# First pass over a symmetric-pattern adjacency matrix: the mirrored tile read from its ring slot in SBUF instead of from a PSUM copy

**Profiler page.** The page is one execution under the profiler, slowest core; times in us unless marked ns, Lnnn a source line. Parts: engine busy times, 40 slices in busy tenths (PEclk is TensorE's granted clock), DMA queues, the critical chain, the costliest instruction groups (busy, mean ns, idle before and its releaser), DMA issues. The chain is left out here.

```text
span 2735.8 us, 37522 instructions
## 1 busy us (share of the span) xinstructions
PE 2469.2 (90%) x10845; PEld 1832.4 (67%) x10845; DVE 2456.7 (90%) x4300; ACT 1502.6 (55%) x2002; POOL 1529.8 (56%) x943
## 2 busy tenths in 40 slices
PE   3999999999999995689965999999999999999997
PEld 2666766666666675566644777777777777777775
DVE  7999899989989989877888989999999999999987
ACT  3433433443433431177755776766667667677665
POOL 1999798897978853277855033333333333333336
PEclk8999999999999998599987999999999999999999
DMA  6888788887888852064543977777766767677742
GB/s 227 337 336 337 295 336 323 326 335 301 336 302 322 330 193 79 4 155 130 149 127 107 368 283 253 259 259 254 260 250 244 264 249 254 247 265 260 252 178 62
DMA packets 208777, 673.40 MB, mean 246 GB/s; under 512 B 15377, under 2 KB 118881, under 8 KB 137953
## 3 DMA queue, kind: packets, MB, share of 16 engines
q1 hardware_dynamic: 204482, 669.90, 68.1%
q10 hardware_dynamic: 4128, 1.61, 0.3%
HBM read 662.51 MB, written 8.95 MB: 245 GB/s over the span
## 5 line engine op out<-in xcount | busy, mean ns | idle before, releaser
L1395 POOL TENSOR_TENSOR h<-h,cb 128x512 f32<-128x512 f32 x256 | 434.5, 1700 | 806.0 <-ACT h L1343 615.2
L548 POOL TENSOR_TENSOR accP<-accP,prod 128x512 f32<-128x512 f32 x450 | 762.4, 1694 | 70.3 <-DVE e_rows L575 11.1
L1406 DVE TENSOR_TENSOR lo<-raw,hi 128x1024 fp32r<-128x1024 f32 x512 | 654.2, 1310 | 58.4 <-ACT hi L1337 50.0
L1337 ACT ACTIVATE hi<-raw 128x1024 fp32r<-128x1024 f32 x512 | 536.7, 1059 | 265.4 <-PE bank L1550 243.1
L484 ACT ACTIVATE hi<-raw 128x1024 fp32r<-128x1024 f32 x272 | 287.6, 1060 | 546.9 <-PE bank L648 532.0
L583 DVE TENSOR_TENSOR lo<-raw,hi 128x1024 fp32r<-128x1024 f32 x272 | 514.7, 1932 | 0.0
L654 PE MATMUL bank<-raw,g 128*128 128x512 f32 x960 | 432.4, 593 | 0.0
L575 DVE CUSTOM_DVE_ANT_0 prod<-bank,raw 128x512 f32<-128x512 f32 x544 | 343.1, 685 | 84.2 <-PE bank L618 76.2
L1548 PE MATMUL bank<-hi,gH 128*128 128x512 f32 x1024 | 402.2, 393 | 12.3 <-DVE lo L1406 12.3
L1549 PE MATMUL bank<-lo,gH 128*128 128x512 f32 x1024 | 400.5, 391 | 0.0
L1550 PE MATMUL bank<-hi,gL 128*128 128x512 f32 x1024 | 400.4, 391 | 0.0
(11 more groups left out here) (211 smaller groups left out, 3872.9 us busy)
## 6 DMA issues: line engine op xcount, KB each, us to landing
raw<-adj_tiles SPq DMA_DIRECT2D x512, 1024.0 KB, 5.0
cb<-c_dram SPq DMA_DIRECT2D x256, 256.0 KB, 5.4
raw<-adj_rows SPq DMA_DIRECT2D x40, 1024.0 KB, 7.4
bt<-x SPq DMA_DIRECT2D x16, 256.0 KB, 2.8
xb_dram<-xn SPq DMA_DIRECT2D x16, 256.0 KB, 2.3
nb<-xb_dram SPq DMA_DIRECT2D x16, 256.0 KB, 5.2
out<-oT SPq DMA_DIRECT2D x16, 256.0 KB, 2.5
stage<-w ACTq DMA_DIRECT2D x2, 512.0 KB, 15.5
```

The costliest lines, as they stand in the source:

```text
L548: nc.gpsimd.tensor_tensor(acc, old, prod[:, u.n % 2, m * W:(m + 1) * W], ALU.add).then_inc(acc_step, 1)
L1337: nc.scalar.activation(hi3[:, (2 * t + h) % 4, :], raw3[:, t % RING3, h * HALF:(h + 1) * HALF], ACT.Copy).then_inc(hi3_done, 1)
L1395: nc.gpsimd.tensor_tensor(h1[:, s % 4, :], h1[:, s % 4, :], cb1[:, (s // 2) % 4, :], ALU.mult).then_inc(scaled3, 1)
L1406: nc.vector.tensor_tensor(lo3[:, slot, :], raw3[:, t % RING3, h * HALF:(h + 1) * HALF], hi3[:, slot, :].bitcast(F32), ALU.subtract).then_i ...
```

**Old kernel.**

- median of 3 runs: 2743.87 us (2741.31 to 2750.26)
- the profiled execution: 2737.6 us, span 2735.8 us
- busy over the span: PE 90%, PEld 67%, VectorE (DVE) 90%, ScalarE (ACT) 55%, GpSimd (POOL) 56%
- the first pass: from about 50 to about 1020 us of the span
- mean granted clock of TensorE: 0.966 of full speed

**Computes.**

```python
def _L0_gnn_ref(node_features, edge_features, adj, weight, bias):
    neighbor_node_features = adj @ node_features
    neighbor_edge_features = jnp.einsum('ij,ji->i', adj, edge_features)[:, None]
    support = jnp.concatenate((node_features, neighbor_node_features, neighbor_edge_features), axis=1)
    return support @ weight + bias
...
x = x + _L0_gnn_ref(_layernorm(x, axis=-1), adj, adj, ...)     # edge_features is adj itself
x = x + _L0_ffn_ref(_layernorm(x, axis=-1)[None], ...)[0]
x = x + _L1_gnn_ref(_layernorm(x, axis=-1), adj, ...)
x = x + _L1_ffn_ref(_layernorm(x, axis=-1)[None], ...)[0]
```

**Change tried.** In the 40 pairs with a tile loaded by rows, VectorE's product reads that tile from its ring slot in SBUF as its first operand. ScalarE's four 128x512 copies into PSUM for each such pair are left out, with their semaphore; the slot of the tile is loaded again once the unit's four products are done, no longer once its copies are. The transposes of the other units, their order and their waits are as before.

```diff
@@ the loads
                         old, was = tiles[t - RING1]
                         if was == "r":
-                            sp.wait_ge(rows_copied, old.reads + BPP)
+                            sp.wait_ge(product_done, 4 * old.n + 4)
@@ ScalarE
-                def copy_rows(u):
-
-                    landed(act, u.tile_r)
-                    for m in range(BPP):
-                        act.wait_ge(product_done, 4 * u.n - 4 + m + 1)
-                        if m == 3 and copied[0]:
-                            act.wait_ge(columns_copied, copied[0])
-                        nc.scalar.activation(PT[m][:], slot(u.tile_r)[:, m * W:(m + 1) * W], ACT.Copy
-                                             ).then_inc(rows_copied, 1)
...
-                    if u.tile_r is not None:
-                        copy_rows(u)
@@ VectorE, products(u)
                     landed(v, t)
+                    if u.tile_r is not None:
+                        landed(v, u.tile_r)
                     for m in range(BPP):
                         if u.tile_r is None:
                             v.wait_ge(turned, u.turns + m + 1)
+                            mirrored = PT[m][:]
                         else:
-                            v.wait_ge(rows_copied, u.reads + m + 1)
+                            mirrored = slot(u.tile_r)[:, m * W:(m + 1) * W]
                         at = u.i * BLOCKS + u.j * BPP + m
                         nc.vector.tensor_tensor_reduce(
-                            prod[:, u.n % 2, m * W:(m + 1) * W], PT[m][:], slot(t)[:, m * W:(m + 1) * W], 1.0, 0.0,
+                            prod[:, u.n % 2, m * W:(m + 1) * W], mirrored, slot(t)[:, m * W:(m + 1) * W], 1.0, 0.0,
                             ALU.mult, ALU.add, e_rows[:, at:at + 1]).then_inc(product_done, 1)
```

More of the change, by code:

```diff
@@ L365, in program @@
         turned = sem("turned")
-        rows_copied = sem("rows_copied")
         product_done = sem("product_done")
@@ L388, in __init__ @@
                 self.tile_b = self.tile_a = self.tile_r = self.pair = None
-                self.turns = self.reads = 0
+                self.turns = 0
         units = []
@@ L396, in program @@
         tiles = []
-        pairs = turns = reads = 0
+        pairs = turns = 0
         for u in units:
-            u.turns, u.reads = turns, reads
+            u.turns = turns
             u.tile_b = len(tiles)
@@ L404, in program @@
                 tiles.append((u, "r"))
-                reads += BPP
             else:
@@ L485, in split @@
                                              ACT.Copy).then_inc(hi_done, 1)
-                def copy_rows(u):
-                    landed(act, u.tile_r)
-                    for m in range(BPP):
-                        act.wait_ge(product_done, 4 * u.n - 4 + m + 1)
-                        if m == 3 and copied[0]:
-                            act.wait_ge(columns_copied, copied[0])
-                        nc.scalar.activation(PT[m][:], slot(u.tile_r)[:, m * W:(m + 1) * W], ACT.Copy
-                                             ).then_inc(rows_copied, 1)
-                copied = [0]
                 def column_sums(g):
-                    copied[0] = g + 1
                     act.wait_ge(columns_summed, g + 1)
```

**Estimate beforehand.** TensorE, full at 22.0 us per three units, bounds the first pass; VectorE would then need 22.4 to 23.2, costing 0.4 to 1.2 us in each of 40 rounds, 16 to 48, taken as 30 over 2744: 2774 us, range 2750 to 2797.

**Outcome.** Run time went up by 2.4%.

The kernel after the change takes 2810.72 us (median of 4 runs, 2808.27 to 2812.56) against 2742.59 us beside it: ratio 1.0244, 95% interval 1.0225 to 1.0264, so it is slower by 2.4%, about 68 us. All of it lies in the first pass: the last add of products starts at 1091.3 us of the span, where before it started at 1020.7.

What follows compares the result with a forecast made beforehand.

Steps and rivals of the forecast that it cites:

- ScalarE's copies are worth nothing: First pass: removing 160 copies from ScalarE, which bounds nothing, is worth about 0.
- VectorE passes TensorE and becomes the limit: First pass: VectorE then needs 22.4 to 23.2 us for three units, more than TensorE's 22.0.
- a round of three units: First pass: two units turned and one by rows, 22.0 us on TensorE, 21.2 on VectorE before the change; 40 such rounds.
- TensorE then waits for the low parts: First pass: TensorE waits for VectorE's low parts, 0.4 to 1.2 us in each of 40 rounds.
- The price of a product by rows, 0.9 to 1.1 us: First pass, VectorE: such a product takes 0.9 to 1.1 us, against 0.61 with one operand in PSUM.
- The sum, 16 to 48 us: First pass: TensorE's waits over 40 rounds, taken as 30 us because rounds near a new group have slack.
- The way to no slowdown: First pass: VectorE's 84 us idle before products exceeds the 64 us added, so time stays 2744 us; chance of same 0.14.
- One engine waits for the other whole: Follow-up theory, first pass: VectorE instructions with both operands in SBUF wait once for GpSimd's running add, about 1.1 us.
- The rival, a shared bandwidth: Follow-up rival, first pass: every element is slower, one wide product takes about 6.8 us, kernel 2795 us or more.
- The later release of the ring slot: Follow-up rival, first pass: late slot release delays loads; alone in the kernel before it gives 2780 us or more.

**Why the prediction had the direction right and the size wrong.**

**The main cause.** After the change four products in each of 40 pairs (the products by rows) read both operands from SBUF while GpSimd adds up earlier products, and 139 of the 160 wait for the GpSimd instruction that is on its way: 1754 ns in the median instead of 685. That is 149 us more on VectorE (492.2 us for all products instead of 343.1); 75.5 us of it filled time in which VectorE had waited, the rest made it the full engine (97 to 100 of every 100 us) and lengthened the pass by 70 us. With GpSimd's adds cut from 512 columns to 64, the products fell to 796 ns, and the kernels with and without the change took 2740.9 and 2742.9 us, where with full adds they take 2810.7 and 2742.6.

**ScalarE's copies are worth nothing: right.** The prediction priced their removal at about 0. With GpSimd's adds cut to 64 columns, the kernel without the copies and the kernel with them took 2740.9 and 2742.9 us.

**VectorE passes TensorE and becomes the limit: right, but by luck in part.** The prediction added the four slower products to what VectorE does in a round of three units, and found more than TensorE's 22.0 us. After the change VectorE is indeed busy 97 to 100 of every 100 us, and TensorE 93 to 98. But the work that VectorE had before was put too high, 21.2 instead of 20.1 us in a round (worked out below). With 20.1 us and the prediction's own 1.2 to 2.0 us more, the round would come to 21.3 to 22.1 us and the forecast to about no slowdown. Two errors of opposite sign gave the right direction.

**TensorE then waits for the low parts: only a small part of it.** From 100 to 1000 us TensorE waited 10.4 us for them and 30.2 us before its transposes, for VectorE's products to free a PSUM bank; before the change its matmuls waited for neither.

**The price of a product by rows, 0.9 to 1.1 us: wrong, and the step that failed.** It was measured at 1617 ns on average and 1754 in the median. The prediction took it from means: a split (the subtraction that makes a low part, with both operands in SBUF) of 1024 columns at 1932 ns where GpSimd works nearly always and 1310 ns where it works less, and a subtraction of 512 columns at 1102 ns. It wrote down no sum; 0.61 to 0.69 us times 1932/1310 is 0.9 to 1.0 us, as if the loss grew with the work. The loss is a nearly fixed amount for each instruction. Minimum, median and maximum of the splits in the kernel before, and of that subtraction:

```profile
L583 DVE TENSOR_TENSOR lo<-raw,hi x272: 1209/2104/2348, 48.5 to 1014.8; 128x1024 fp32r<-128x1024 f32 x136
...
L1411 DVE TENSOR_TENSOR hL<-h,hH x256: 676/686/1795, 1595.2 to 2729.3; 128x512 fp32r<-128x512 f32 x128
```

A free split takes 1.21 us and one in the median 2.10 us, so 0.9 us is lost; after the change the median is 2.28 us and the loss 1.07 us. A product of half that width loses 1.07 us too, and where one product of 128x2048 stood in place of the four, it lost 1.08 us (3.37 instead of 2.29). The price could be read ahead: a product on its own, 0.69 us, plus the 0.9 us that a split loses gives 1.6 us. The subtraction at 1102 ns, which the prediction leaned on, is a mean over a pass in which GpSimd is idle more often than busy, so it mixes free and held-up instructions: its median is 686 ns, that of a free product of the same width, and its maximum 1795 ns, that of a held-up one.

**The sum, 16 to 48 us: too low through that term, and partly hidden by a second one.** The forecast was VectorE's work in a round of three units, less the 22.0 us that TensorE needs for it, times 40 rounds. The four products were put at 1.2 to 2.0 us more in each round; they cost 4 x (1617 - 685) = 3.7 us. The work that VectorE had already was put at 21.2 of 22.0 us in a round, with each pair of splits at 4.33 us, a long one (twice the median split is 4.21 us, twice the mean 3.86); VectorE's busy time from 100 to 1000 us of the kernel before is 820 of 900 us, or 20.1 us in a round. With both terms mended, 20.1 + 3.7 - 22.0 = 1.8 us in each of 40 rounds is 72 us, and the pass grew by 70.

**The way to no slowdown, all added work going into idle time: wrong by the size of the added work.** The prediction's strongest argument against itself set 64 us of added work against 84 us in which VectorE waited before its products. VectorE did use nearly all of that time, 75.5 us; but 149 us of work came.

**One engine waits for the other whole; they do not share.** The Trainium skill, page "SBUF — State Buffer", section "SBUF: two separate sides", says of the port pair that VectorE and GpSimd share: it is an "**exclusive lock**, not a bandwidth split", taken for a whole instruction by whichever starts first, a GpSimd operation or, against one that reads SBUF, a VectorE operation with two SBUF inputs. This case agrees, GpSimd's adds reading SBUF: products take either 0.68 or about 1.75 us, and the loss is the same 1.07 or 1.08 us at 512 and at 2048 columns. The rival, a shared bandwidth, would have left the product of 128x2048 at 6.8 us, as much as the four that it replaced; it took 3.37.

**The later release of the ring slot plays no part.** It is the one other thing that the change does to the order of the work, and loads do come late after the change (ScalarE's splits waited 138 us for them). Put alone into the kernel before, it gave 2744.2 us, ratio 0.9994 (0.9984 to 1.0003), and in the changed kernel itself VectorE, which sets the pace, waited for no load from 100 to 1000 us.

**What to carry to other kernels.**

Before an operand of VectorE is moved from PSUM to SBUF to save a copy, look at what GpSimd does at that time: if it works through long instructions on SBUF, count one wait, nearly as long as such an instruction, for every VectorE instruction that now has both operands in SBUF, not a percentage of its work. Read the minimum and the median of such a group, not its mean: two levels in the durations (here 0.68 and 1.75 us) say that instructions wait for one another whole. Fewer and wider instructions cut VectorE's waits, but then GpSimd waits longer in its turn (its adds took 825.7 us beside one product of 128x2048, 772.9 beside four of 128x512), so both engines' totals must be added up against the one that bounds the pass; a copy on an engine with room to spare, as ScalarE's here, can be the cheap way to keep the two apart.

**What the runs showed of the hardware that was not expected.**

- The wait is nearly constant over the width of the waiting instruction: after the change 1.07 us in the median split of 1024 columns (2276 ns, 1207 when free) and 1.07 us in a product of 512, and 1.08 us in one of 2048, beside GpSimd adds that take 1.26 us when free. In the kernel before the median split lost 0.90 us.
- It shrinks with the GpSimd instruction: beside adds cut to 64 columns, which take 0.32 us, the median product lost 0.11 us (796 against 685 ns). In both cases the wait is some 0.2 us shorter than the add.
- The engines took turns: of the 160 products by rows 139 met an add, so that the median (1754 ns) lies next to the maximum (1784 ns). The wait stands in the busy time of the product and not in idle time, so that VectorE reads as 97 to 100% busy.
